# One column of gathered node rows fetched by single-row transfers from the sync engine

## What was changed

GpSimd leaves out the two gathers of the first column of turn 48 (column 192). In their place the sync engine loads that column's 128 pairs of row numbers into one partition of SBUF during turn 1 (four transfers, element by element), and waits for them at the end of turn 2. In each of the 40 looped turns it reads three pairs of row numbers into registers and issues, for each number, one transfer of a row of 256 bytes from x to a list in DRAM: six a turn. After its turn 47 it does so for the eight pairs that are left (16 transfers), waits for all 256, loads the list into the ends buffer with one transfer, and goes on with turn 48. TensorE waits for that transfer before it turns the columns of turn 48.

```diff
@@
+    COLUMN = EDGE_COLS - G
@@
+        column_idx = sb("column_idx", [1, P, 2], I32)
@@
+        column_rows = nc.dram_tensor("column_rows", [P, 2 * D], F32).ap()
@@
+        ROWS = P // (LOOPED // RING * RING - RING)
+        MOVED = ROWS * (LOOPED // RING * RING - RING)
@@ sync engine
+            def list_column():
+
+                for k, table in enumerate((dst, src)):
+                    rows = table[0:(P - 1) * EDGE_COLS].rearrange("(p t) -> t p", p=P - 1)
+                    sp.dma_start(column_idx[0:1, 0:P - 1, k], rows[COLUMN:COLUMN + 1, :],
+                                 allow_slow_non_contiguous=True).then_inc(column_listed, 16)
+                    sp.dma_start(column_idx[0:1, P - 1:P, k],
+                                 table[E - EDGE_COLS + COLUMN:E - EDGE_COLS + COLUMN + 1].rearrange(
+                                     "(p t) -> p t", p=1), allow_slow_non_contiguous=True).then_inc(column_listed, 16)
+
+            def move_rows(edge_at):
+                _, rows = nc.values_load_multi_w_load_instructions(
+                    column_idx[0:1, edge_at, :].rearrange("o e s -> o (e s)"), engines=[mybir.EngineType.SP], min_val=0,
+                    max_val=N - 1, skip_runtime_bounds_check_because="each is the row of a node")
+                for side, row in enumerate(rows):
+                    sp.dma_start(column_rows[edge_at, side * D:(side + 1) * D], x[bass.ds(row, 1), :]).then_inc(
+                        column_moved, 16)
+
+            def move_some(t):
+                if isinstance(t.i, int):
+                    return
+                for n in range(ROWS):
+                    move_rows(bass.ds(t.linear(ROWS * RING, ROWS * (RING * t.shift + t.j) - ROWS * RING + n), 1))
+
             def turn(t):
                 store_kept(t.back(RING))
                 store(t.back(RING))
                 loads(t)
+                move_some(t)
                 if t.is_number(1):
                     small_loads()
+                    list_column()
+                if t.is_number(2):
+                    sp.wait_ge(column_listed, 4 * 16)
@@
-            run_turns(sp, turn, LOOPED, TURNS + RING - 2)
+            run_turns(sp, turn, LOOPED, TURNS - 1)
+            for n in range(MOVED, P):
+                move_rows(slice(n, n + 1))
+            sp.wait_ge(column_moved, 16 * 2 * P)
+            wait_turn(sp, turned, Turn(sp, 0, TURNS - 1).back(RING))
+            sp.dma_start(ends[:, 0, 0].rearrange("p s d -> p (s d)"), column_rows[:]).then_inc(column_loaded, 16)
+            for k in range(TURNS - 1, TURNS + RING - 2):
+                turn(Turn(sp, 0, k))
@@ GpSimd, gathers
-                for tile in range(G):
+                for tile in range(1 if t.is_number(TURNS - 1) else 0, G):
@@ TensorE, turn 48
-            pe.wait_ge(gathered[last.j], last.count(16 * 2 * G) - 2 * 16)
+            pe.wait_ge(column_loaded, 16)
+            pe.wait_ge(gathered[last.j], last.count(16 * 2 * G) - 2 * 2 * 16)
```

More of the change, by code:

```diff
@@ L290, in gnn_layer @@
         end_gathered = sem("end_gathered")
+        column_listed = sem("column_listed")
+        column_moved = sem("column_moved")
+        column_loaded = sem("column_loaded")
         end_turned = sem("end_turned")
```

## The program it belongs to

```python
h = jnp.maximum(_layernorm(x, axis=-1), 0.0)
z = jnp.concatenate([h[dst], h[src], edge_attr], axis=1)          # 25000 x 192
signal = softplus(batchnorm(z @ W_core.T + b_core))               # mean and variance over all edges
gate = sigmoid(batchnorm(z @ W_filter.T + b_filter))
out = x + h + segment_sum(gate * signal, dst, num_segments=100000)
```

## Where the time went without the edit

| what | value |
|---|---|
| median of 3 runs | 774.56 us (773.62 to 774.77) |
| the profiled execution's own time | 774.48 us |
| its span in the trace | 772.8 us |
| GpSimd busy | 566.9 us (73%) |
| VectorE busy | 559.6 us (72%) |
| ScalarE busy | 388.0 us (50%) |
| TensorE matmul busy | 376.7 us (49%) |
| last gather of the first stage begins | 492.66 us |
| statistics of all edges aggregated | 501.73 us |
| first operation of the second stage begins | 503.50 us |

### Its profile

One profiled execution on the slowest core, in us unless ns is written; L12 is line 12 of the kernel. 1 busy time (PEld: TensorE's weight loads), 2 busy tenths in 40 slices (PEclk: granted clock), 3 DMA queues, 4 the chain that ended last, 5 costly groups with the idle time before them and its releaser, 6 DMA issues. The chain is left out here.

```text
span 772.8 us, 8839 instructions
## 1 busy us (share of the span) xinstructions
PE 376.7 (49%) x1191; PEld 225.6 (29%) x1191; DVE 559.6 (72%) x1194; ACT 388.0 (50%) x885; POOL 566.9 (73%) x608
## 2 busy tenths in 40 slices
PE   0655555556665556555654566754333333333300
PEld 0333333333333333333332333433222222222200
DVE  0899989999998989999889898575554455445530
ACT  1455445555545444454445554587555655565510
POOL 7777777777777777777777777457777777777773
PEclk9988888888888867888789888955555555555555
DMA  5255555555554555555555543311111111111000
GB/s 149 73 176 163 171 168 170 168 170 167 167 170 149 156 163 166 158 166 164 161 169 169 168 139 111 93 51 60 43 50 50 50 43 50 50 49 43 30 23 11
DMA packets 49547, 89.66 MB, mean 116 GB/s; under 512 B 15169, under 2 KB 24111, under 8 KB 49536
## 3 DMA queue, kind: packets, MB, share of 16 engines
q1 hardware_dynamic: 30416, 70.91, 28.1%
q0 software_dynamic: 18960, 18.54, 9.6%
q10 hardware_dynamic: 160, 0.10, 0.0%
HBM read 51.82 MB, written 38.45 MB: 117 GB/s over the span
## 5 line engine op out<-in xcount | busy, mean ns | idle before, releaser
L487 POOL DMA_INDIRECT ends<-in_x,gather_idx x360 | 339.8, 944 | 109.7 <-issue 109.7
L525 POOL DMA_INDIRECT out<-edge,scatter_idx x195 | 191.7, 983 | 72.9 <-issue 46.0
L789 PE MATMUL turned_ps<-ident,ends 128*128 128x128 f32 x192 | 41.8, 358 | 183.8 <-DMA ends<-in_x,gather_idx 176.8
L630 ACT ACTIVATE node_ln<-node_var,eps 128x17 f32<-128x17 f32 x46 | 14.3, 310 | 161.3 <-DVE node_var L1011 161.3
L789 PEld LDWEIGHTS turned_ps<-ident,ends 128*128 128x128 f32 x192 | 27.3, 178 | 193.6 <-issue 150.9
L1045 DVE SCALAR_TENSOR_TENSOR row_ps<-node_y,row_ps 128x448 f32<-128x448 f32 x138 | 74.5, 540 | 12.2
L806 PE MATMUL var_ps<-ends_sq,mean_of 128*128 128x512 f32 x96 | 79.6, 927 | 2.7 <-ACT ends_sq L622 2.7
L1200 DVE COPY scatter_idx<-run_idx 128x4 int32 (+1 forms) x48 | 8.3, 172 | 94.7 <-DMA out<-edge,scatter_idx 94.7
L904 PE MATMUL turned_ps<-ident,ends_t 128*128 128x128 f32 x194 | 53.9, 434 | 46.9 <-ACT ends_t L706 41.9
L1054 DVE TENSOR_TENSOR node_y<-row_ps,nodes 128x448 f32<-128x448 f32 x138 | 73.5, 532 | 3.2
L811 PE MATMUL pre_ps<-edge_t,wt_edge 128*128 128x256 f32 x192 | 74.7, 531 | 0.8 <-ACT pre L607 0.8
(11 more groups left out here) (172 smaller groups left out, 745.9 us busy)
## 6 DMA issues: line engine op xcount, KB each, us to landing
nodes<-in_x SPq DMA_DIRECT2D x45, 544.0 KB, 5.3
out<-node_y SPq DMA_DIRECT2D x45, 544.0 KB, 3.0
y_keep<-keep_t SPq DMA_DIRECT2D x49, 128.0 KB, 2.3
nodes<-y_keep SPq DMA_DIRECT2D x49, 128.0 KB, 2.6
ends<-in_x,gather_idx POOLq DMA_INDIRECT x360, 2.4
edge<-in_edge_attr SPq DMA_DIRECT2D x49, 112.0 KB
out<-edge,scatter_idx POOLq DMA_INDIRECT x195, 2.1
edge<-in_edge_attr SPq DMA_DIRECT2D x49, 15.0 KB
```

The source lines that it names most:

```text
L487: pool.indirect_dma_start(out=ends[:, t.j, tile, side, :], out_offset=None, in_=x, in_offset=bass.IndirectOffsetOnAxis(ap=index, axis=0),) ...
L525: pool.indirect_dma_start(out=out, out_offset=bass.IndirectOffsetOnAxis(ap=scatter_idx[:, t.j, tile:tile + 1], axis=0), in_=value[:, t.j, ...
L789: last = nc.tensor.transpose(turned_ps[b][:, tile * P:(tile + 1) * P], ends[:, t.j, tile].rearrange("p s d -> p (s d)"), ident[:])
```

## A guess before measuring

GpSimd was taken to pace the first stage at about 10 us a turn, with a TensorE, ScalarE and VectorE chain ending it. Minus 0.5 us for gathers, plus 0 to 1 us for late edge rows: 774.4 us, range 773.0 to 779.5.

## Measured

The edit cost 4.5% of the run time.

The changed kernel took 809.87 us (median of 4 runs, 807.18 to 810.67) beside 774.66 us for the kernel before on the same chip: a ratio of 1.045, 95% interval 1.0427 to 1.0473. It is 35 us slower.

The account below looks back on a forecast made before the run.

Parts of the forecast that it names:

- two gathers fewer give back at most 0.6 us: End of first stage, turn 48: dropping two gathers gains at most about 0.6 us, as a TensorE, ScalarE and VectorE chain ends it.
- three pairs add 4 to 5 us to the 3 us of a turn: Sync engine in the loop: three pairs add 4 to 5 us to 3 us of issue, fitting a 10 us turn.
- the 1.2 to 1.7 us that were estimated for a pair: Sync engine: estimated cost of one pair of rows with its register load, from about 0.55 us of issue per transfer.
- a pair of 2 us or more would cost about 3.5 us at the end of the stage: Turn 48: dear register loads land edge rows near 492, TensorE stands still 3.5 us, about 778 us; slower overall 0.35.
- the eight pairs after turn 47, by delaying the edge rows of turn 48, cost 0 to 1 us: Tail: eight pairs end at 478 to 482, edge rows go out at about 481 to 486, adding 0 to 1 us.

## Looking back

### Why the prediction was wrong

The prediction was 774.4 us, no change, with a range up to 779.5 us; the kernel took 809.87 us. The main cause: in each looped turn the three register loads and six row transfers cost the sync engine 6.96 us on top of 3.70 us for its other transfers, 10.66 us (11.06 us on average over the loop), where GpSimd, which had set the pace, needs 10 us. The sync engine became the slowest engine of the loop, used up its lead of some buffers by about 156 us of the run, and TensorE then waited for the edge rows that it loads: it was 33 us late at turn 44. With nothing of the change undone but the edge loads issued by ScalarE, the kernel took 775.07 us beside 774.37 us before, a ratio of 1.0003 (0.9993 to 1.0012).

- *That two gathers fewer give back at most 0.6 us, since the end of the stage is not GpSimd's.* Nothing measured speaks against it: with the edge loads moved to ScalarE, the changed kernel was no faster than the one before. The half microsecond was not measured by itself; a gain and a loss of that size could both hide in the interval.
- *That three pairs add 4 to 5 us to the 3 us of a turn, and that the loop keeps its pace.* This is the step that failed. The transfer's issue was sized right (0.52 us measured for a row, 0.55 us taken). Two of them with a register load (0.48 us) are 1.52 us, within the 1.2 to 1.7 us that were estimated for a pair. What the estimate had next to no room for is the register work and the steps between, 0.8 us a pair, so a pair in looped code cost 2.3 us. Three of them took 7.0 us, and the other transfers 3.7 us where 3 was counted. The errors are small by themselves, but the room was 10 us. Leaving out the register loads alone, with the same traffic, brought the kernel to 776.22 us; two pairs a turn in place of three brought it to 777.93 us.
- *That a pair of 2 us or more would cost about 3.5 us at the end of the stage, 778 us.* The dear pair was named, but its price was worked out for the eight pairs of the tail alone. The same number was not put into the loop, where 3 times 2.3 us and 3.7 us are over 10 us and the excess comes back every turn. That is why the range ended 30 us short.
- *That the eight pairs after turn 47, by delaying the edge rows of turn 48, cost 0 to 1 us.* Too small: with the loop's pairs left out the kernel took 777.06 us beside 774.16, and the statistics came 2.9 us later. From its edge rows before the eight pairs to the column's load the sync engine took 19.0 us there, and 16.8 us in the changed kernel, not 12 to 16.
- How the changed kernel's 35.25 us divide: VectorE normalised the ends of turn 44 33.2 us late, those of turns 45 and 46 32.9 us late, and aggregated the statistics 35.25 us late. So the loop made about 33 us. The tail, with a wait of TensorE for the edge rows of turn 48 of 3.72 us, made about 2.4 us. TensorE turned the ends of turn 46 only 28.7 us late, once the looped pairs were over, but that brought nothing: VectorE was no less late for it.

The Trainium skill, in "DMA: Bandwidth & Descriptors", section "Latency and other measured facts", gives a floor of about 600 ns for a register load (tensor_load). The loads of the changed kernel took 472 ns at the least and 482 ns in the median, below that floor, so the measurement, not that figure, is used above. By that figure a load would be 0.12 us dearer, and the turn, by this estimate, still longer.

That the small transfers themselves cost nothing that the runs can see was shown too. With all 240 looped transfers in place and the looped loads gone, the gathers' queue took 13.4% of the DMA engines' span (9.6% before), the stores of y landed in 2.7 us after 2.3, and the kernel took 776.22 us, no more than with the loop's pairs left out (777.06 us). And with a sixth of these transfers but 12 loads a turn it took 855.95 us.

### What to carry to other kernels

An engine that only issues transfers has a budget too: add up, per turn, its issues (about 0.5 us each here), its register loads (0.48 us) and its register work, and hold the sum against the turn of the engine that sets the pace, before anything is moved onto it. A price that is uncertain has to be put into every place where it is paid, the loop first: there a miss of 1 us a turn comes back 40 times, less the lead that the buffers give. Work taken off the busiest engine only in the last turn brought nothing measurable here, where the end of the stage is a chain through other engines.

### What the runs showed of the hardware that was not expected

A row of 256 bytes from DRAM to DRAM is 32 packets. The run with 12 loads and one row a turn had 32644 packets in the sync engine's queue, the one with the loop's pairs left out 31364: 1280 more for 40 row transfers. The trace lists the size of each packet, and the 1280 are 640 of 16 bytes and 640 of 4 bytes, so a row travels as 16 packets of 16 bytes, with 16 of 4 bytes beside them. The Trainium skill ("DMA: Bandwidth & Descriptors", section "Why a DMA increments its semaphore by 16 and not by 1") says that a contiguous run can be split so that it spreads over up to 16 DMA engines. The 16 packets of 16 bytes agree with one for each of 16 engines, though it is not shown which engines they were.

The 240 small transfers made the gathers' packets take longer (14.2% of the engines' span after 9.6%, for nearly as many bytes; 13.4% in the run without the looped loads, 10.6% in that without the loop's pairs), while a gather's time on GpSimd stayed at 944 ns.

A register load did not have one price. With the edge loads on ScalarE, the first load of a turn, right behind the load of the nodes, took 1.5 to 2.1 us in nine looped turns spread over the run, and the other two about 0.48 us. What it waited for there stays open.
